# A fused layer kernel in which the WKV sums move to VectorE, the shared chunks are fetched singly and the token exchange stands two units later

## The chip, the cores and the metric

The kernel is one program on one core of a Trainium2 chip. The core has TensorE (matrix products, writes PSUM), VectorE, ScalarE (activation functions from tables), GpSimd, and SyncE (SP), which here only issues DMAs. Each engine runs its own stream of instructions in order; semaphores connect them. The metric is the device time of one execution in microseconds (us).

## What is computed

Two layers, each an attention substitute and a mixture of experts, each added to x (8 sequences of 128 tokens, 256 features). The first substitute is a long convolution, the second the WKV recurrence; what the change touches lies in the second layer's WKV and in the first mixture, beside which it runs.

```python
def _wkv(time_decay, time_first, k, v):
    w, u = -jnp.exp(time_decay), time_first
    def step(carry, kv_t):
        aa, bb, pp = carry
        kt, vt = kv_t
        ww = u + kt
        q = jnp.maximum(pp, ww)
        e1, e2 = jnp.exp(pp - q), jnp.exp(ww - q)
        y_t = (e1 * aa + e2 * vt) / (e1 * bb + e2)
        q2 = jnp.maximum(pp + w, kt)
        e1b, e2b = jnp.exp(pp + w - q2), jnp.exp(kt - q2)
        return (e1b * aa + e2b * vt, e1b * bb + e2b, q2), y_t
    ...
x = x + _L0_xattn_ref(ctx, ctx, _layernorm(x), ssm_kernel, D, 8)
x = x + _L0_ffn_ref(_layernorm(x), gate_w, w1, w2, shared_w1, shared_w2)      # 16 experts, 6 chosen, + shared
x = x + _L1_xattn_ref(8, 128, 256, time_decay, time_first, _layernorm(x), ctx)  # _wkv over time
x = x + _L1_ffn_ref(_layernorm(x), w_norm, w_router, w_gate, w_up, w_down,      # 32 experts, 4 chosen,
                    sw_gate, sw_up, sw_down, w_shared_gate)                     # 128 places each, + shared
```

## The kernel before

**Stages.** The convolution takes the first 75 us or so. Then comes one long block. Its first part is a loop over "units" n: units 0 to 24 are the 25 chunks of 128 hidden rows of the first mixture for the first half of the batch (4 sequences, 512 tokens), units 25 to 49 the same chunks for the second half, units 50 to 55 and 56 to 61 the six shared chunks of the second layer's mixture for the two halves (NCH = 25, NSC = 6, NUB = 50, NU = 62). Then come the 32 experts of the second layer, with rows gathered and scattered through DRAM.

**One unit.** SP loads the chunk's weights (load_chunk, 384 KB, four buffers WRAW). ScalarE rounds it to WHI (round_chunk), VectorE (from unit 3 on) or GpSimd takes the remainder WLO (chunk_rest); precision comes from three products of rounded parts and remainders. For units 25 and later the remainder isn't computed again: SP has stored it to low_parts (store_low), and GpSimd's queue loads it (load_low). TensorE makes gate and up (gate_up(n), 12 matmuls of 512 columns), ScalarE the SiLU (silu_step), GpSimd multiplies by the router's factors (weighted; their rows are spread by SP from DRAM, L625), VectorE multiplies with up (hidden), ScalarE rounds (round_hidden), VectorE takes the remainder (hidden_rest), and TensorE makes the down product (down(n-2), 12 matmuls of 256 columns) behind gate_up(n).

**Order.** Nothing is scheduled: each engine's stream is written out by hand, with `if n == ...` for the work between the units. The remainders of the six shared chunks of the second layer are made in the loop by separate_round (ScalarE, units 6, 8, ...), separate_rest (VectorE, units 7, 9, ...) and a store by SP (units 9, 11, ...); their raw form comes by one DMA to TRAW, a view of the area AREA. AREA holds WKV's tiles later.

**WKV of a half h (u = 2h and 2h+1, its two groups of 128 channels).** The maxima come from a scan (gaps), the four factors from ScalarE's exponentials (raised, factors). Then weights_sum(u) multiplies by the values and scans the denominator's sum BB; values_sum(u) scans the numerator's sum AA and multiplies VE; the two parts are added to EE and VE. For the first half VectorE adds (both_parts); for the second TensorE does so in PSUM with the identity (denominator, numerator, accumulate; L1537, L1538). The reciprocal is exp(-ln(den)) on ScalarE (reciprocals, L851 and L854) with a correction step on VectorE (correction, quotient, L1152 to L1161). TensorE transposes the result back to tokens (tokens_out, L1558), VectorE adds it to x (add_pairs, L1168), takes statistics (half_statistics, d_variance), normalises (d_input, d_normal), TensorE transposes (d_features) and multiplies by the router (router), and VectorE selects experts (largest, choose, select), with softmax_powers on ScalarE in the middle.

**Around the second half.** TensorE's stream behind the loop is gate_up(50) ... down(52), denominator(2), gate_up(55), down(53), denominator(3), down(54), down(55), numerator(2), numerator(3), tokens_out(1), d_features(1), router(1), gate_up(56), gate_up(57), down(56), queue_counts (L1585, L1586), and so on. ScalarE's reciprocals(1) stand behind the SiLUs of units 54 and 55 and the rounding of chunks 56 and 57. VectorE's positions() waits for queue_counts. An activation needs its table in ScalarE; a table load is placed by the compiler where the next function isn't in the present table, 27 of them in the trace.

## Time and profile before

| | us |
|---|---|
| median of 3 runs | 549.15 (547.79 to 550.0) |
| profiled execution, its own time | 546.0 |
| its span, first to last instruction | 544.3 |
| TensorE busy | 440.1 |
| VectorE busy | 356.8 |
| ScalarE busy | 258.2 |
| loop over units 0 to 49, first SiLU of unit 0 to that of unit 50 | 90.1 to 319.7 |
| second half's WKV, to its tokens' addition | 341.3 to 365.3 |
| first gather of experts' rows | 421.0 |

In a row of a timeline stand the start in us from the span's start, the duration, the engine, the line, the operation and its tiles; the bracket gives how long the engine idled before it and what it waited for. SPq, POOLq, DVEq are the queues or sequencers of the engines. A granted clock (PEclk) of 1.00 is 2.4 GHz for TensorE, 0.50 is 1.2 GHz. SiLU n is the instruction of L806 of unit n: unit 4 at 105.92, unit 8 at 129.19.

### The profile page before, as it was taken

The numbers are of one execution on the slowest core, as the hardware profiler recorded it, in microseconds if no ns is written. First come the engines' busy times: TensorE is split into PE (matmuls) and PEld (weight loads), VectorE is DVE, ScalarE is ACT, GpSimd is POOL, SyncE is SP. The second block draws the span as 40 slices with busy tenths as digits, with TensorE's granted clock in tenths as the row PEclk, the third lists the DMA queues.
The fourth block names the chain that finished last, engine by engine and source line by source line (L and its number), as shares of the span: only waits on it lengthen the run. The fifth ranks groups of instructions, "written<-read, shape, count | busy, mean of one in ns | idle before, by whom it ended". The sixth has DMA issues, their size and how long they took to land.

```text
span 544.3 us, 7120 instructions
## 1 busy us (share of the span) xinstructions
PE 440.1 (81%) x2300; PEld 362.8 (67%) x2300; DVE 356.8 (66%) x612; ACT 258.2 (47%) x458; POOL 216.2 (40%) x211
## 2 busy tenths in 40 slices
PE   0899729979999999999879999765889697898800
PEld 0544327868888888888768978534678596787700
DVE  4899974628877746558678568746677475555434
ACT  1311044525555446687827549732422386776600
POOL 3499621114223331444334620003000777775443
PEclk9999857979999999999999999885899699998955
DMA  8870020698899997778678764253000579999392
GB/s 296 284 273 0 1 58 1 208 401 285 280 307 315 278 299 209 217 215 249 192 232 250 205 205 123 65 153 125 1 0 2 153 250 283 291 293 286 100 313 80
DMA packets 43165, 105.85 MB, mean 194 GB/s; under 512 B 5986, under 2 KB 13291, under 8 KB 42168
## 3 DMA queue, kind: packets, MB, share of 16 engines
q1 hardware_dynamic: 33864, 82.52, 47.2%
q0 software_dynamic: 8400, 22.67, 14.1%
q8 instruction: 19, 0.31, 0.2%
q10 hardware_dynamic: 864, 0.19, 0.2%
q14 instruction: 18, 0.15, 0.1%
HBM read 82.90 MB, written 22.74 MB: 194 GB/s over the span
## 4 chain that ended last, share of the span: by engine, by line
PE 44%; DVE 12%; DMA 11%; ACT 9%; issue 8%; POOL 1%; SPq 1%; DVEq 0%; ACTq 0%; POOLq 0%
PE PS L1481 21%; PE PS L1500 11%; DMA y_rows<-AREA,DST 7%; PE PS L1617 3%; PE PS L1639 2%; DMA WRAW<-in_wall 2%; DVE HLO L1037 2%; ACT HHI L812 1%; DVE HF L1030 1%; DVE X L1444 1%; ACT WHI L790 1%; DMA ROWS<-y_rows 1%; PE PS L1577 1%; PE PS L1510 1%; ACT L806 1%
## 5 line engine op out<-in xcount | busy, mean ns | idle before, releaser
L1037 DVE TENSOR_TENSOR HLO<-HF,HHI 128x512 fp32r<-128x512 f32 x62 | 69.1, 1114 | 69.2 <-ACT HHI L812 66.0
L1481 PE MATMUL PS<-XHI,WHI 128*128 128x512 f32 x248 | 102.2, 412 | 3.6 <-DVE WLO L1052 3.6
L720 POOL TENSOR_TENSOR MIX<-SGF,MIX 128x512 f32<-128x512 f32 x44 | 58.8, 1335 | 112.9 <-ACT SGF L806 76.5
L1481 PE MATMUL PS<-XLO,WHI 128*128 128x512 f32 x248 | 100.2, 404 | 0.0
L1481 PE MATMUL PS<-XHI,WLO 128*128 128x512 f32 x248 | 99.4, 401 | 0.0
L806 ACT ACTIVATE SGF<-PS 128x512 f32<-128x512 f32 x62 | 37.0, 597 | 112.7 <-PE PS L1481 112.6
L1500 PE MATMUL PS<-WHI,HHI 128*128 128x256 f32 x248 | 71.9, 290 | 8.3 <-DVE HLO L1037 8.3
L1500 PE MATMUL PS<-WLO,HHI 128*128 128x256 f32 x248 | 70.2, 283 | 0.0
L1500 PE MATMUL PS<-WHI,HLO 128*128 128x256 f32 x248 | 70.2, 283 | 0.0
L1481 PEld LDWEIGHTS PS<-XHI,WHI 128*128 128x128 f32 x248 | 48.9, 197 | 13.1 <-DVE WLO L1052 3.8
L1500 PEld LDWEIGHTS PS<-WHI,HHI 128*128 128x128 f32 x248 | 47.5, 192 | 13.5 <-DVE HLO L1037 11.4
L731 POOL DMA_INDIRECT AREA<-xn_rows,SRC x32 | 34.7, 1086 | 53.6 <-DVEq L1288 44.1
L1481 PEld LDWEIGHTS PS<-XHI,WLO 128*128 128x128 f32 x248 | 48.4, 195 | 10.9
L790 ACT ACTIVATE WHI<-WRAW 128x768 fp32r<-128x768 f32 x62 | 51.6, 836 | 7.7 <-DMA WRAW<-in_wall 7.7
L1481 PEld LDWEIGHTS PS<-XLO,WHI 128*128 128x128 f32 x248 | 48.9, 197 | 8.7 <-issue 0.5
L1500 PEld LDWEIGHTS PS<-WLO,HHI 128*128 128x128 f32 x248 | 47.5, 191 | 1.9 <-issue 0.2
L1500 PEld LDWEIGHTS PS<-WHI,HLO 128*128 128x128 f32 x248 | 47.4, 191 | 0.0
L713 POOL DMA_DIRECT2D WLO<-low_parts x37 | 21.1, 572 | 61.5 <-PE PS L1500 60.3
L812 ACT ACTIVATE HHI<-HF 128x512 fp32r<-128x512 f32 x62 | 38.7, 624 | 10.0 <-DVE HF L1030 9.9
L1639 PE MATMUL PS<-MIX,AT 88*128 88x256 f32 x128 | 34.6, 393 | 9.7 <-ACT AT L883 9.7
L737 POOL DMA_INDIRECT y_rows<-AREA,DST x32 | 33.9, 1058 | 19.8 <-ACT AREA L911 11.8
L310 POOL TENSOR_TENSOR KV<-ROWS 128x1024 f32<-128x1024 f32 x16 | 30.8, 1944 | 15.4 <-PE PS L411 8.1
(214 smaller groups left out, 811.5 us busy)
## 6 DMA issues: line engine op xcount, KB each, us to landing
WRAW<-in_wall SPq DMA_DIRECT2D x62, 384.0 KB, 4.5
WLO<-low_parts POOLq DMA_DIRECT2D x37, 384.0 KB, 4.5
W<-in_w SPq DMA_DIRECT2D x16, 704.0 KB, 5.6
low_parts<-WLO SPq DMA_DIRECT2D x25, 384.0 KB, 4.1
MIX<-in_w SPq DMA_DIRECT2D x8, 704.0 KB
y_rows<-ZR SPq DMA_DIRECT2D x16, 256.0 KB, 9.1
MIX<-cw_rows SPq DMA_DIRECT2D x16, 256.0 KB, 5.2
ROWS<-y_rows SPq DMA_DIRECT2D x3, 1024.0 KB, 6.0
```

Of the source, the lines that this page charges most:

```text
L310: nc.gpsimd.tensor_tensor(KV[:, h % KVR, :, :, :], c.rearrange("p n (i o) -> p n i o", o=1).broadcast_to([P, KT * NB, HD, HD]), c.rearrang ...
L713: nc.gpsimd.dma_start(WLO[:, n % WLR, :], low_dram[source(n)]).then_inc(low_in[n % WLR], 16)
L720: nc.gpsimd.tensor_tensor(SGW[:, n % 2, :], SGF[:, n % 2, :], CWB[:, x % CWR, :], ALU.mult).then_inc(f_weighted, 1)
L731: nc.gpsimd.indirect_dma_start(XG[:, j % GR, :], None, xn_dram, bass.IndirectOffsetOnAxis(ap=SRC[:, j:j + 1], axis=0)).then_inc(gathered[j ...
L737: nc.gpsimd.indirect_dma_start(y_dram, bass.IndirectOffsetOnAxis(ap=DST[:, j:j + 1], axis=0), Y[:, j % RING, :], None, bounds_check=K1 * N ...
L790: nc.scalar.activation(WHI[:, n % WCH, :], WRAW[:, n % RAW, :], ACT.Copy).then_inc(w_rounded, 1)
L806: nc.scalar.activation(SGF[:, n % 2, :], PS[:, b_gate + n % 2, :], ACT.Silu).then_inc(f_silu, 1)
L812: nc.scalar.activation(HHI[:, n % 3, :], HF[:, n % 2, :], ACT.Copy).then_inc(f_hhi, 1)
L1037: nc.vector.tensor_tensor(HLO[:, n % 3, :], HF[:, n % 2, :], HHI[:, n % 3, :].bitcast(F32), ALU.subtract).then_inc(f_hlo, 1)
L1481: last = nc.tensor.matmul(PS[:, bank, :], low(w, n)[:, col:col + P], a[:, k, half(h), :].rearrange("p b t -> p (b t)"), start=(m == 0), st ...
L1500: last = nc.tensor.matmul(out_, a[:, n % 3, t * P:(t + 1) * P], low(w, n)[:, KT * 2 * P:], start=(c == 0 and t % 2 == 0 and m == 0), stop= ...
L1639: last = nc.tensor.matmul(PS[:, b_dn + j % 2, 0:C], AT[:, j % 2, k, :], W2_1[:, j % WR2, k, :], start=(k == 0), stop=(k == 1))
```

## The change

It has four parts.

1. The raw shared chunks come by six DMAs of 384 KB, one per chunk, issued by SP in units 2, 4, ... 12 behind the unit's load_chunk, each with a semaphore of its own (t_raw[c]). Before, one DMA of 2304 KB stood ahead of the loop. separate_round, separate_rest and their stores move two units back (8, 9 and 11 on).
2. WKV: denominator(u) and numerator(u) are now VectorE's for both halves. In the first half they stand at units 34, 36 and 37, 38. TensorE's accumulations are gone, and with them the semaphores for them; correction and quotient read SBUF for both halves.
3. ScalarE: reciprocals(h), which took both logarithms and then both exponentials, becomes reciprocal(u), a logarithm and its exponential, behind a named load of a table that has both. In the second half the load stands behind the rounding of chunk 55; softmax_powers(0), raised, factors and reciprocal(2), reciprocal(3) follow without another load. SiLU 54 stands behind all of these.
4. The first half's tokens and all that follows them stand two units later (correction and quotient one unit); largest(0) and choose(0) move from units 47 and 49 into the second half's stretch. In the second half VectorE's correction and quotient stand ahead of hidden(54) and hidden(55), TensorE's tokens_out(1) ahead of down(54), and queue_counts ahead of down(56). GpSimd's memset and plain(0) move from units 45 and 47 to 47 and 49.

```diff
@@ -638,7 +638,6 @@
                 sp.wait_ge(f_cwrow, 16)
                 for n in range(NSH, NSH + 2):
                     spread(n)
-                sp.dma_start(TRAW[:, :, :], wall[:, NCH:NCH + NSC, :]).then_inc(t_raw, 16)
                 store_low(0)
                 store_low(1)
                 for n in range(NU):
@@ -648,8 +647,11 @@
                         store_low(n + 2)
                     if n + RAW + 2 < NU:
                         load_chunk(n + RAW + 2)
-                    if n in range(9, 9 + 2 * NSC, 2):
-                        c = (n - 9) // 2
+                    if n in range(2, 2 + 2 * NSC, 2):
+                        c = (n - 2) // 2
+                        sp.dma_start(TRAW[:, c, :], wall[:, NCH + c, :]).then_inc(t_raw[c], 16)
+                    if n in range(11, 11 + 2 * NSC, 2):
+                        c = (n - 11) // 2
                         sp.wait_ge(t_lo, c + 1)
                         sp.dma_start(low_dram[NCH + c], TLO[:, c % 2, :]).then_inc(t_out[c % 2], 16)
                     if NUB + 4 <= n < NUB + 4 + WR2 // 4:
@@ -658,7 +660,7 @@
                         sp.wait_ge(f_weighted, NR)
                         sp.dma_start(W2_1[:, 4 * q:4 * q + 4, :, :],
                                      w2_1[:, 4 * q:4 * q + 4, :, :]).then_inc(ring_w2[q], 16)
-                    if n == 45:
+                    if n == 47:
                         rows_out(0)
                 rows_out(1)
...
@@ -844,14 +845,11 @@
                     nc.scalar.activation(EE[:, u % KT, :, 1:], EE[:, u % KT, :, 1:], ACT.Exp, bias=TOPS[:, 0:1],
                                          scale=-1.0).then_inc(c_exp, 1)
 
-                def reciprocals(h):
-                    for u in (2 * h, 2 * h + 1):
-                        act.wait_ge(c_den[h], u % KT + 1)
-                        den = side(u) if h else unit(EE, u)
-                        nc.scalar.activation(unit(GUESS, u), den, ACT.Ln).then_inc(c_ln, 1)
-                    for u in (2 * h, 2 * h + 1):
-                        act.wait_ge(c_ln, u + 1)
-                        nc.scalar.activation(unit(GUESS, u), unit(GUESS, u), ACT.Exp, scale=-1.0).then_inc(c_guess, 1)
+                def reciprocal(u):
+                    act.wait_ge(c_den, u + 1)
+                    nc.scalar.activation(unit(GUESS, u), unit(EE, u), ACT.Ln).then_inc(c_ln, 1)
+                    act.wait_ge(c_ln, u + 1)
+                    nc.scalar.activation(unit(GUESS, u), unit(GUESS, u), ACT.Exp, scale=-1.0).then_inc(c_guess, 1)
 
                 def d_features_out(h):
                     for k in range(KT):
...
@@ -951,15 +949,15 @@
                         raised(1)
                         factors(1)
                     if n == 38:
-                        reciprocals(0)
-                    if n == 43:
+                        nc.scalar.preload_act_table_set("natural_log_exp_and_others")
+                        reciprocal(0)
+                        reciprocal(1)
+                    if n == 45:
                         d_deviation(0)
-                    if n == 45:
+                    if n == 47:
                         d_features_out(0)
-                    if n == 46:
+                    if n == 49:
                         logits_out(0)
-                    if n == 48:
-                        softmax_powers(0)
                 for n in (50, 51):
                     silu_step(n)
                     round_hidden(n - 1)
@@ -976,17 +974,20 @@
                 gap_parts(3)
                 round_hidden(53)
                 round_chunk(55)
+                nc.scalar.preload_act_table_set("natural_log_exp_and_others")
+                softmax_powers(0)
                 raised(2)
                 factors(2)
                 raised(3)
                 factors(3)
+                reciprocal(2)
+                reciprocal(3)
                 silu_step(54)
                 silu_step(55)
                 round_hidden(54)
                 round_hidden(55)
                 round_chunk(56)
                 round_chunk(57)
-                reciprocals(1)
                 d_deviation(1)
                 d_features_out(1)
                 logits_out(1)
...
@@ -1131,32 +1132,28 @@
                     nc.vector.tensor_tensor_scan(unit(BB, u), unit(E1B, u), unit(E2B, u), 0.0,
                                                  ALU.mult, ALU.add).then_inc(c_bb, 1)
 
-                def values_sum(u):
-                    v_do(nc.vector.tensor_tensor_scan(unit(AA, u), unit(E1B, u), unit(VB, u), 0.0, ALU.mult, ALU.add))
+                def denominator(u):
                     dve.wait_ge(c_exp, 3 * u + 3)
                     v_link(nc.vector.tensor_tensor(VE[:, u % KT, :, :], EE[:, u % KT, :, :], values(u), ALU.mult))
-                    nc.vector.engine_nop().then_inc(c_ve, 1)
-
-                def both_parts(u):
-
                     dve.wait_ge(c_bb, u + 1)
                     nc.vector.tensor_tensor(EE[:, u % KT, :, 1:], EE[:, u % KT, :, 1:], BB[:, u % KT, :, 0:P - 1],
-                                            ALU.add).then_inc(c_den[0], 1)
+                                            ALU.add).then_inc(c_den, 1)
+
+                def numerator(u):
+                    v_link(nc.vector.tensor_tensor_scan(unit(AA, u), unit(E1B, u), unit(VB, u), 0.0, ALU.mult, ALU.add))
                     nc.vector.tensor_tensor(VE[:, u % KT, :, 1:], VE[:, u % KT, :, 1:], AA[:, u % KT, :, 0:P - 1],
-                                            ALU.add).then_inc(c_num[0], 1)
+                                            ALU.add).then_inc(c_num, 1)
 
                 def correction(u):
 
                     dve.wait_ge(c_guess, u + 1)
-                    den = side(u) if u // KT else unit(EE, u)
-                    nc.vector.scalar_tensor_tensor(unit(TT, u), den, -1.0, unit(GUESS, u),
+                    nc.vector.scalar_tensor_tensor(unit(TT, u), unit(EE, u), -1.0, unit(GUESS, u),
                                                    ALU.mult, ALU.mult).then_inc(c_tt, 1)
 
                 def quotient(u):
 
-                    dve.wait_ge(c_num[u // KT], u % KT + 1)
-                    num = side(u) if u // KT else unit(VE, u)
-                    v_link(nc.vector.tensor_tensor(unit(AA, u), num, unit(GUESS, u), ALU.mult))
+                    dve.wait_ge(c_num, u + 1)
+                    v_link(nc.vector.tensor_tensor(unit(AA, u), unit(VE, u), unit(GUESS, u), ALU.mult))
                     dve.wait_ge(c_tt, u + 1)
                     nc.vector.scalar_tensor_tensor(unit(YF, u), unit(TT, u), 2.0, unit(AA, u),
                                                    ALU.add, ALU.mult).then_inc(c_y, 1)
...
@@ -1386,19 +1381,22 @@
                 excess(2)
                 excess(3)
                 hidden_rest(53)
+                choose(0)
                 select(0)
                 weights_sum(2)
-                values_sum(2)
+                denominator(2)
                 weights_sum(3)
-                values_sum(3)
+                denominator(3)
+                numerator(2)
+                numerator(3)
+                correction(2)
+                correction(3)
+                quotient(2)
+                quotient(3)
                 hidden(54)
                 hidden(55)
                 hidden_rest(54)
                 hidden_rest(55)
-                correction(2)
-                correction(3)
-                quotient(2)
-                quotient(3)
                 add_pairs(1)
                 half_statistics(1, c_added)
                 d_variance(1)
...
@@ -1669,21 +1651,17 @@
                 down(51)
                 gate_up(54)
                 down(52)
-                denominator(2)
                 gate_up(55)
                 down(53)
-                denominator(3)
+                tokens_out(1)
                 down(54)
                 down(55)
-                numerator(2)
-                numerator(3)
-                tokens_out(1)
                 d_features(1)
                 router(1)
                 gate_up(56)
                 gate_up(57)
+                queue_counts()
                 down(56)
-                queue_counts()
                 gate_up(58)
                 down(57)
                 gate_up(59)
```

Three places as rows of the built programs, each engine's instructions in their order:

SP ahead of the loop and in its first units, before (AREA is TRAW, MIX the factor rows):

```order
L625 DMA MIX<-cw_rows 80x512
L641 DMA AREA<-in_wall 128x4608
L617 DMA low_parts<-WLO 128x768 x3
L613 DMA WRAW<-in_wall 128x768
L617 DMA low_parts<-WLO 128x768
L613 DMA WRAW<-in_wall 128x768
L617 DMA low_parts<-WLO 128x768
L613 DMA WRAW<-in_wall 128x768
L625 DMA MIX<-cw_rows 96x512
```

The same after:

```order
L625 DMA MIX<-cw_rows 80x512
L617 DMA low_parts<-WLO 128x768 x3
L613 DMA WRAW<-in_wall 128x768
L617 DMA low_parts<-WLO 128x768
L613 DMA WRAW<-in_wall 128x768
L617 DMA low_parts<-WLO 128x768
L613 DMA WRAW<-in_wall 128x768
L652 DMA AREA<-in_wall 128x768
L625 DMA MIX<-cw_rows 96x512
```

The fetch of 4608 columns is gone from ahead of the stores and of chunk 6; one of 768 columns stands behind chunk 8.

TensorE at the counts (L1585, L1586 before; L1567, L1568 after), before:

```order
L1500 MATMUL PS<-WHI,HHI 128x256
L1500 MATMUL PS<-WLO,HHI 128x256
L1500 MATMUL PS<-WHI,HLO 128x256
L1585 MATMUL PS<-SEL,UPPER 128x256
L1586 MATMUL PS<-SEL,ONES 128x256
L1481 MATMUL PS<-XHI,WHI 128x512
```

After:

```order
L1479 MATMUL PS<-XHI,WHI 128x512
L1479 MATMUL PS<-XLO,WHI 128x512
L1479 MATMUL PS<-XHI,WLO 128x512
L1567 MATMUL PS<-SEL,UPPER 128x256
L1568 MATMUL PS<-SEL,ONES 128x256
L1498 MATMUL PS<-WHI,HHI 128x256
```

The counts stand ahead of down(56) and not behind it.

VectorE's second half, from the scan of the second group on, before (L1152 is the correction):

```order
L1130 TENSOR_TENSOR AREA<-AREA,ROWS 128x512
L1131 SCALAR_TENSOR_TENSOR AREA<-AREA 128x512
L1135 SCALAR_TENSOR_TENSOR AREA<-AREA 128x512
L1137 TENSOR_TENSOR AREA<-AREA,ROWS 128x512
L1138 ISA
L1030 TENSOR_TENSOR HF<-SGF,PS 128x512 x2
L1037 TENSOR_TENSOR HLO<-HF,HHI 128x512 x2
L1152 SCALAR_TENSOR_TENSOR AREA<-PS,AREA 128x512 x2
L1159 TENSOR_TENSOR AREA<-PS,AREA 128x512
```

After (L1150 is the correction):

```order
L1131 TENSOR_TENSOR AREA<-AREA,ROWS 128x512
L1132 SCALAR_TENSOR_TENSOR AREA<-AREA 128x512
L1137 TENSOR_TENSOR AREA<-AREA,ROWS 128x512
L1139 TENSOR_TENSOR AREA<-AREA 128x4x127
L1143 SCALAR_TENSOR_TENSOR AREA<-AREA 128x512
L1144 TENSOR_TENSOR AREA<-AREA 128x4x127
L1143 SCALAR_TENSOR_TENSOR AREA<-AREA 128x512
L1144 TENSOR_TENSOR AREA<-AREA 128x4x127
L1150 SCALAR_TENSOR_TENSOR AREA<-AREA 128x512 x2
L1156 TENSOR_TENSOR AREA<-AREA 128x512
```

The scans of the numerators (L1135 before, L1143 after) moved behind both denominators, an addition each for denominator (L1139) and numerator (L1144) came in, and the hidden products and remainders of units 54 and 55 (L1030, L1037) no longer stand ahead of the correction.

## Rows read from the trace of the kernel before

**Rows 1.** The page's first part: busy us (share of the span) and instructions.
```profile
PE 440.1 (81%) x2300; PEld 362.8 (67%) x2300; DVE 356.8 (66%) x612; ACT 258.2 (47%) x458; POOL 216.2 (40%) x211
```

**Rows 2.** Windows, TensorE: stretch, its us, PE busy (instructions), PEclk, DMA share, GB/s.
```profile
116.00:120.00 4.00, 3.57 (x8) 0.50 1.01 393
...
128.00:132.00 4.00, 4.00 (x24) 1.00 0.87 284
...
381.00:383.00 2.00, 2.00 (x6) 0.50 0.00 0
```

**Rows 3.** Timeline, ScalarE, units 4 to 8: start, us, instruction [idle before <-releaser].
```profile
105.92 0.60 ACT L806 ACTIVATE SGF<-PS 128x512 f32<-128x512 f32 x1 [2.33 <-PE PS L1481]
...
114.54 0.84 ACT L790 ACTIVATE WHI<-WRAW 128x768 fp32r<-128x768 f32 x1 [7.50 <-DMA WRAW<-in_wall]
...
125.01 0.60 ACT L806 ACTIVATE SGF<-PS 128x512 f32<-128x512 f32 x1 [0.82 <-PE PS L1481]
...
129.19 0.60 ACT L806 ACTIVATE SGF<-PS 128x512 f32<-128x512 f32 x1 [2.33 <-PE PS L1481]
```

**Rows 4.** DMA issues: out<-in, queue, count, KB each, median us to landing.
```profile
WRAW<-in_wall SPq DMA_DIRECT2D x62, 384.0 KB, 4.5
...
AREA<-in_wall SPq DMA_DIRECT2D x1, 2304.0 KB, 10.2
```

**Rows 5.** Timeline, ScalarE, reciprocals of the first half (unit 38).
```profile
263.75 1.28 ACT L854 ACT_TABLE_LOAD   x1
265.04 1.16 ACT L854 ACTIVATE AREA<-AREA 128x512 f32<-128x512 f32 x2
```

**Rows 6.** Timeline, TensorE: idle time ahead of it in units 40, 41 and 49.
```profile
270.07 0.39 PE L1500 MATMUL PS<-WHI,HHI 128*128 128x256 f32 x1 [1.39 <-DVE HLO L1037]
...
277.36 1.09 PE L1558 MATMUL PS<-IDENT,AREA 128*128 128x128 f32 x8 [2.84 <-DVE AREA L1161]
...
316.56 0.38 PE L1500 MATMUL PS<-WHI,HHI 128*128 128x256 f32 x1 [0.54 <-DVE HLO L1037]
```

**Rows 7.** Timeline, ScalarE: softmax of the first half; rounding of chunk 55.
```profile
312.25 0.31 ACT L870 ACTIVATE EX<-SH 128x128 f32<-128x128 f32 x1
...
312.47 0.19 ACT L871 ACTIVATE SIG<-LG 128x4 f32<-128x4 f32 x1
...
337.35 0.83 ACT L790 ACTIVATE WHI<-WRAW 128x768 fp32r<-128x768 f32 x1
```

**Rows 8.** Timeline, VectorE: unit 41; choose(0); select(0); second half's first and last step.
```profile
274.33 1.65 DVE L1161 SCALAR_TENSOR_TENSOR AREA<-AREA 128x512 f32<-128x512 f32 x1
...
317.03 0.28 DVE L1219 TENSOR_REDUCE MX<-EX 128x4 f32<-128x128 f32 x1
...
318.73 0.28 DVE L1229 TENSOR_TENSOR EQ<-PR,M 128x128 f32<-128x128 f32 x1
...
338.08 0.28 DVE L1234 TENSOR_REDUCE MX<-GT 128x4 f32<-128x128 f32 x1
...
339.92 0.42 DVE L1243 TENSOR_TENSOR_SCAN RK<-RES,SEL 128x128 f32<-128x128 f32 x1
...
341.28 0.69 DVE L1130 TENSOR_TENSOR AREA<-AREA,ROWS 128x512 f32<-128x512 f32 x1 [0.94 <-ACT AREA L842]
...
365.31 1.29 DVE L1168 TENSOR_TENSOR X<-PS,X 128x512 f32<-128x512 f32 x2 [0.75 <-PE PS L1558]
```

**Rows 9.** Groups by line, VectorE, 341 to 365.2: out<-in xcount | busy us, mean ns | idle.
```profile
L1131 DVE TENSOR_TENSOR_SCAN AREA<-AREA 128x512 f32<-128x512 f32 x2 | 2.5, 1225 | 0.1
...
L1161 DVE SCALAR_TENSOR_TENSOR AREA<-AREA 128x512 f32<-128x512 f32 x2 | 1.4, 692 | 0.1
...
L1137 DVE TENSOR_TENSOR AREA<-AREA,ROWS 128x512 f32<-128x512 f32 x2 | 1.3, 666 | 0.0
```

**Rows 10.** Timeline, TensorE's down(56) and VectorE's copy of the counts.
```profile
389.15 0.39 PE L1500 MATMUL PS<-WHI,HHI 128*128 128x256 f32 x1 [1.38 <-DVE HLO L1037]
...
391.73 0.43 DVE L1249 COPY TOT<-PS 128x256 f32<-128x256 f32 x1 [2.64 <-PE PS L1586]
```

70 lines of the change are left out of this document (27 added, 43 removed).

## The prediction

> **What bounds the kernel now.** I read the busy shares first: TensorE is busy 440.1 of 544.3 us, VectorE 356.8 and ScalarE 258.2 [rows 1], so a microsecond is worth something only where TensorE waits or is slowed. Then I read TensorE's timeline for idle time in front of its instructions, and at each such place the timeline of the engine it waits for. In the long loop over 50 units a unit without trouble takes 4.18 us from one SiLU to the next (125.01 to 129.19 [rows 3]), and TensorE is busy 4.00 of 4.00 us there (128 to 132 [rows 2]). So the loop runs at TensorE's pace, and ScalarE, VectorE, GpSimd and the DMA queues have slack of one to several units. Outside of that pace there are four kinds of places, and the change touches all of them: a starved stretch at the start of the loop [rows 3], three short waits between units 38 and 49 [rows 6], the WKV of the second half of the batch, in which VectorE and ScalarE form a chain and TensorE has little to do [rows 8], and the counting for the router's queues [rows 10].
>
> **Term 1: the shared chunks are fetched one by one.** The removed instruction is one DMA of 2304 KB that took 10.2 us to land; the chunk loads of the loop, of 384 KB, take 4.5 us in the median [rows 4]. It stood ahead of chunk 6 in SP's queue, and ScalarE waited 7.50 us for that chunk (114.54 [rows 3]); after the wait TensorE had 0.50 of its clock for 116 to 120, although DMA ran at 393 GB/s and was full [rows 2]. From SiLU 4 to SiLU 7 it is 125.01 - 105.92 = 19.09 us, against 3 x 4.18 = 12.54: **6.55 us lost** [rows 3]. The change issues six DMAs of 384 KB in its place, in units 2, 4, ... 12, each behind the unit's chunk load. The 2.36 MB thus leave the place ahead of chunk 6. What remains ahead of it are three stores of 384 KB and the factor rows; at 393 GB/s [rows 2] three stores and the chunk itself are 1.57 MB, or 4.0 us (an estimate), about one unit; a miss of 1 us is caught, as TensorE uses that chunk a unit after ScalarE has rounded it. The bytes do not vanish. In units 2 to 12 two units now move two chunk loads, two stores of remainders, one shared chunk (5 x 0.393 MB) and about 2 x 0.262 MB of factor rows, 2.49 MB in 8.36 us, 298 GB/s. That is what units 9 to 19 moved before, when they stored the shared remainders in the same rhythm, and there TensorE did not wait: 284 GB/s at a share of 0.87 for 128 to 132 [rows 2] would be 326 GB/s at full share. Units 11 and 12 now carry a fetch and a store; the four chunk buffers cover that. The waits for the fetches stand on ScalarE two units later than before (units 8 to 18), six units after their issue, so they cost nothing. I take 6.5; bounds 0 and 6.55.
>
> **Term 2: one table for logarithm and exponential in unit 38.** Before, ScalarE loads a table for the logarithm, one for the exponential (1.28 us, 263.75 [rows 5]) and one for SiLU before SiLU 39, and all wait behind it; TensorE then waits 1.39 us for a hidden remainder (270.07 [rows 6]). One load goes. Each exponential now follows its own logarithm and must wait for it, for which no row gives a price; between 0 and one more table's worth I take 0.2, since two dependent steps lose only the overlap of neighbouring instructions. Gain 1.1, bounds 0 and 1.39. In the trace the exponential starts at 265.04, 1.29 us after its load began, so a load costs 1.28 and no more [rows 5]. The Trainium skill (ScalarE: Activation LUTs, What ACT_TABLE_LOAD costs) adds a drain of about 1.38 us to each load, and says that logarithm and exponential have a common set, so that one load serves both; this trace has a load of its own for the exponential, and no drain behind it. By the page's 2.66 us this term would be capped by the wait, 1.39, and the sum 0.3 larger.
>
> **Term 3: tokens two units later.** TensorE transposes the first half's WKV output in unit 41 and waits 2.84 us there for the quotients, which VectorE computes in unit 40 (277.36 [rows 6]). Now corrections and quotients stand one unit later (40, 41), the transposes two later (43), so VectorE has at least one unit of 4.18 us more, which is over 2.84. The sums move as well: numerators go to units 37 and 38, and VectorE has as much work as before. Everything behind (statistics, normalisation, features, router) moves by two units in unchanged mutual order, on TensorE, ScalarE, VectorE, GpSimd and SP's row store. On GpSimd the additions of plain(0) move from unit 47 to 49; queued behind them is the load of unit 53's remainder, which is wanted three units later. Gain **2.84**, bounds 0 and 2.84. The softmax of the first half leaves unit 48 with its two table loads; the wait of 0.54 us at 316.56 [rows 6] goes. Gain **0.5**.
>
> **Term 4: the second half's WKV wholly on VectorE.** Before: from the first value product at 341.28 to the addition of the tokens at 365.31 it is 24.03 us [rows 8], in which VectorE hands denominators and numerators to TensorE and back. After, step by step. ScalarE is through with chunk 55 at 337.35 + 0.83 = 338.2; a load of 1.28, 0.31 and 0.19 for the softmax powers, with the overlap seen there, give 339.9 [rows 7]. VectorE is free at 338.08 but choose(0) waits for those; choose(0) takes 317.03 to 318.73 + 0.28, 1.98 us; select(0) 338.08 to 339.92 + 0.42, 2.26 us [rows 8]. The first value product starts at 339.9 + 1.98 + 2.26 = 344.1, **2.9 later** than before. Then, per unit, two scans (1.225), three products or additions without scalar (0.666) and four operations of 0.69: 2.45 + 2.0 + 2.76 = 7.21, for two units 14.4 us [rows 9]; the added two denominators and two numerators are in it. ScalarE's logarithms and exponentials (0.6 each, as the SiLU of the same size [rows 3]) run beside the numerators: the last denominator stands 5 us ahead of the first correction. Quotients ready: 358.5. VectorE now does both hidden products and remainders of units 54 and 55 before it adds tokens, three operations of 0.69 and one of ScalarE's of 0.6 in a row, 2.7 us; TensorE's transposes (1.09, [rows 6], or twice that at the half clock) are hidden under it. The addition starts at 361.2 instead of 365.31: gain **4.1**. TensorE's eight accumulations disappear, but it gains nothing by itself: it waits some 14 us for the quotients, and the downs 54 and 55 stand behind the transposes. A unit's 12 matmuls of 512 columns and 12 of 256 take 4.18, so the 24 of 256 columns take an estimated 2.8 us, 5.6 at the half clock, and end before d_normal(1) needs a bank or add_shared(0) its sum. Bounds: 4.1 - 4 if the operations run apart from each other with an extra 0.2 each for 18 of them, 4.1 + 4 if TensorE, now busy shortly before the router, finds the full clock there; 381 to 383 was at 0.50 though busy for all of 2.00 us [rows 2], so each 2 us of such work would shrink to 1.
>
> **Term 5: counts ahead of down(56).** VectorE idles 2.64 us until the counts arrive at 391.73. TensorE idles 1.38 us ahead of down(56) at 389.15 and does the counts behind it [rows 10]. Down(56) is a third of a unit, 1.4 us, so the counts take 391.73 - 389.15 - 1.4 = 1.2. Now they stand first: TensorE is free at 387.8, so they end at 389.0, before VectorE is free, at 391.73 - 2.64 = 389.1. Gain **2.6**, bounds 1.4 and 2.64; down(56) is late by nothing, down(57) waits for VectorE as before.
>
> **Sum.** 6.5 + 1.1 + 2.8 + 0.5 + 4.1 + 2.6 = 17.6 us. All five lie one behind another, and what follows the tables (experts) is not touched. The profiled execution took 546.0 us around its span of 544.3, so 528.4; it lay 3.15 below the median of 549.15, which gives **531.5** for the median.
>
> **Rivals.** (A) The starvation only moves: stores, chunks and factor rows fill the queue for 10 us at 393 GB/s, and the pieces delay the factor rows behind them. Against it: one unit of slack on each. Price 6.5, time 538. (B) The second half gains nothing: a wait for ScalarE appears among the denominators, or TensorE, idle for 14 us where it was idle in pieces, starts cold and makes add_shared(0) and the router wait. For it: full dependence on one engine. Price 4 to 6, time 536 to 538. (C) Contention: the quotients of the first half again run beside GpSimd's products, where such an operation took 1.65 us (274.33) and not the 0.69 it takes alone [rows 8, 9]; four such excesses of 0.96 reach into unit 42, and the 2.84 come back, 534.5. The Trainium skill (SBUF — State Buffer, SBUF: two separate sides) has a VectorE operation with two SBUF inputs and a GpSimd operation exclude each other for a whole instruction; the 1.65 agrees with it. (D) The waits are mere shadows of others and the change does little: 546. (E) **Slower**: DMA cannot carry units 2 to 12. Now 298 GB/s are asked; every pair of units is bound by DMA below that, and at 200 GB/s takes 12.5 instead of 8.4 us, 4.1 x 5.5 = 22.5 over eleven units, more than the 17.6 won: 554. It decides from 2.49 MB in 11.6 us on, 215 GB/s. Against it stand 284 and 393 GB/s [rows 2].
>
> **How the numbers follow.** Forecast 0.64 (527 to 534.5), A 0.11, B 0.12, C 0.05, D 0.04, E 0.04. Two in ten may be left out: the range from 526.5 to 538.5 takes in A, B, C and the bounds of term 4. About 0.5%, 2.7 us, is what a measurement of this kernel can tell from no change: faster by more 0.92, within 0.04, slower 0.04.
>
> **What would show it.** Right: SiLU 4 to SiLU 7 in about 12.6 us, no idle of ScalarE over 1 us for a chunk; 22 table loads instead of 27; no wait ahead of the token transposes of the first half and about 14 us ahead of those of the second; the first value product of the second half about 2.9 us later, the token addition 4 us earlier, relative to chunk 55's rounding; VectorE's idle ahead of the counts' copy under 0.5. Wrong: a unit interval over 4.3 us in units 5 to 14, a wait of VectorE for ScalarE before a correction, a granted clock of 0.50 for longer than before behind the transposes, or an expert phase longer than now.

## The result, and the profile of the changed kernel

| | before | changed |
|---|---|---|
| median, us | 548.47 (545.14 to 550.0, 4 runs) | 527.61 (525.16 to 528.53, 4 runs) |
| profiled execution, its span | 546.0, 544.3 | 528.53, 526.5 |

The ratio is 0.9621, with a 95% interval from 0.9564 to 0.9677: the changed kernel is faster by 3.8%. The forecast was 531.5 with a range from 526.5 to 538.5; the time lies 3.9 us below the forecast, inside the range and near its lower end. The first part of the changed kernel's page, to be read against [rows 1]:

```profile
PE 428.1 (81%) x2284; PEld 358.4 (68%) x2284; DVE 355.8 (68%) x616; ACT 251.7 (48%) x453; POOL 217.4 (41%) x211
```

TensorE has 16 instructions fewer, the second half's sums, and 12.0 us less busy time, in which less time at the half clock is included; VectorE has taken the sums over and is still not busier.

The start of the long loop, first ScalarE's timeline (SiLU 4, the round of chunk 6, SiLU 7; SiLU is now L807), then TensorE's, then TensorE's windows (as in [rows 2]), then the DMA issues:

```profile
107.40 0.60 ACT L807 ACTIVATE SGF<-PS 128x512 f32<-128x512 f32 x1 [2.33 <-PE PS L1479]
110.31 0.85 ACT L792 ACTIVATE WHI<-WRAW 128x768 fp32r<-128x768 f32 x1 [1.80 <-DMA WRAW<-in_wall]
...
121.43 0.60 ACT L807 ACTIVATE SGF<-PS 128x512 f32<-128x512 f32 x1 [1.22 <-PE PS L1479]
```
```profile
119.73 0.50 PE L1479 MATMUL PS<-XHI,WHI 128*128 128x512 f32 x1 [1.23 <-DVE WLO L1053]
```
```profile
112.00:116.00 4.00, 4.00 (x24) 1.00 1.03 361
116.00:120.00 4.00, 2.77 (x18) 1.00 1.03 406
```
```profile
WRAW<-in_wall SPq DMA_DIRECT2D x62, 384.0 KB, 4.8
...
AREA<-in_wall SPq DMA_DIRECT2D x6, 384.0 KB, 6.4
```

ScalarE's wait for a chunk shrank from 7.50 us [rows 3] to 1.80, and SiLU 4 to SiLU 7 takes 14.03 us instead of 19.09. It isn't 12.54: DMA is still full (shares of 1.03), and TensorE waits 1.23 us at 119.73 for a weight remainder. All of the loss lies between SiLU 6 and SiLU 7, 5.67 us where a unit takes 4.18. That remainder came late because VectorE stood at a factor row: GpSimd's product and VectorE's next operation waited 7.38 and 4.70 us, and the remainder is queued right behind them. (The view names SiLU 5 as the releaser of the 7.38, but that had ended at 112.18. Besides it the product waits for its factor row and for an older use of its buffer, and in e9 below the view names the row's transfer, MIX<-cw_rows, for the same wait.) The rows of GpSimd and of VectorE:

```profile
116.74 1.29 POOL L722 TENSOR_TENSOR MIX<-SGF,MIX 128x512 f32<-128x512 f32 x1 [7.38 <-ACT SGF L807]
```
```profile
118.12 0.69 DVE L1031 TENSOR_TENSOR HF<-MIX,PS 128x512 f32<-128x512 f32 x1 [4.70 <-POOL MIX L722]
118.73 0.95 DVE L1053 TENSOR_TENSOR WLO<-WRAW,WHI 128x768 fp32r<-128x768 f32 x1
```

The reciprocals of the first half on ScalarE, answering to [rows 5]: one load, then each exponential behind its own logarithm.

```profile
257.37 1.28 ACT L952 ACT_TABLE_LOAD   x1
258.66 0.63 ACT L850 ACTIVATE AREA<-AREA 128x512 f32<-128x512 f32 x1
259.33 0.63 ACT L852 ACTIVATE AREA<-AREA 128x512 f32<-128x512 f32 x1
...
261.16 1.28 ACT L807 ACT_TABLE_LOAD   x1
```

The token transposes of both halves on TensorE, answering to [rows 6], with no wait for the first half and 13.61 us for the second (of whose eight the row counts the first three):

```profile
277.68 1.03 PE L1540 MATMUL PS<-IDENT,AREA 128*128 128x128 f32 x8
...
349.31 0.90 PE L1540 MATMUL PS<-IDENT,AREA 128*128 128x128 f32 x3 [13.61 <-DVE AREA L1158]
```

VectorE, answering to [rows 8]: the last quotient of the first half, the wait for the softmax ahead of choose(0), the first value product of the second half, its last quotient, the addition of the tokens, and the copy of the counts [rows 10]:

```profile
273.24 1.67 DVE L1158 SCALAR_TENSOR_TENSOR AREA<-AREA 128x512 f32<-128x512 f32 x1
...
331.07 0.29 DVE L1216 TENSOR_REDUCE MX<-EX 128x4 f32<-128x128 f32 x1 [1.76 <-ACT SIG L869]
...
335.29 0.67 DVE L1131 TENSOR_TENSOR AREA<-AREA,ROWS 128x512 f32<-128x512 f32 x1
...
348.56 0.69 DVE L1158 SCALAR_TENSOR_TENSOR AREA<-AREA 128x512 f32<-128x512 f32 x1
...
351.76 1.28 DVE L1165 TENSOR_TENSOR X<-PS,X 128x512 f32<-128x512 f32 x2
...
374.13 0.42 DVE L1246 COPY TOT<-PS 128x256 f32<-128x256 f32 x1
```

From the first value product to the last quotient's end it is 13.96 us, without a gap: VectorE is the only bound there. The copy of the counts waits for nothing; before it waited 2.64 us. The trace has 22 table loads, as forecast, where it had 27.

### The profile page after: what moved, and what is told of

Its sections match the earlier page's. It is cut to its first block, busy times and chain, and to the rows that moved or that the text cites. A ratio compares the mean times of both kernels' runs of the same rounds, so it can differ in the third digit from the quotient of the medians.

```text
span 526.5 us, 7093 instructions
## 1 busy us (share of the span) xinstructions
PE 428.1 (81%) x2284; PEld 358.4 (68%) x2284; DVE 355.8 (68%) x616; ACT 251.7 (48%) x453; POOL 217.4 (41%) x211
## 3 DMA queue, kind: packets, MB, share of 16 engines
q0 software_dynamic: 8400, 22.67, 14.4%
## 4 chain that ended last, share of the span: by engine, by line
PE 47%; DVE 13%; DMA 10%; ACT 6%; issue 6%; SPq 2%; POOL 2%; DVEq 0%; ACTq 0%; POOLq 0%
PE PS L1479 23%; PE PS L1498 13%; DMA y_rows<-AREA,DST 7%; PE PS L1599 3%; PE PS L1621 2%; DVE HLO L1038 1%; DVE X L1442 1%; PE PS L1508 1%; ACT HHI L813 1%; DMA MIX<-cw_rows 1%; DVE HF L1031 1%; DMA ROWS<-y_rows 1%; POOL AREA L733 1%; PE PS L1559 1%; DVE ROWS L167 1%
## 5 line engine op out<-in xcount | busy, mean ns | idle before, releaser
L1038 DVE TENSOR_TENSOR HLO<-HF,HHI 128x512 fp32r<-128x512 f32 x62 | 66.7, 1078 | 66.2 <-ACT HHI L813 65.0
L1479 PE MATMUL PS<-XHI,WHI 128*128 128x512 f32 x248 | 98.8, 399 | 1.2 <-DVE WLO L1053 1.2
L1479 PE MATMUL PS<-XLO,WHI 128*128 128x512 f32 x248 | 98.1, 396 | 0.0
L1479 PE MATMUL PS<-XHI,WLO 128*128 128x512 f32 x248 | 97.5, 393 | 0.0
L807 ACT ACTIVATE SGF<-PS 128x512 f32<-128x512 f32 x62 | 36.9, 597 | 106.6 <-PE PS L1479 106.5
L1479 PEld LDWEIGHTS PS<-XHI,WHI 128*128 128x128 f32 x248 | 47.6, 192 | 9.9 <-DVE WLO L1053 1.4
L1479 PEld LDWEIGHTS PS<-XHI,WLO 128*128 128x128 f32 x248 | 47.2, 190 | 10.4
L1479 PEld LDWEIGHTS PS<-XLO,WHI 128*128 128x128 f32 x248 | 47.5, 192 | 7.8
L1290 DVE TENSOR_TENSOR WLO<-W,WHI 128x704 fp32r<-128x704 f32 x32 | 28.6, 894 | 13.2 <-ACT WHI L893 13.1
```

The lines of the kernel that those rows point to most:

```text
L807: nc.scalar.activation(SGF[:, n % 2, :], PS[:, b_gate + n % 2, :], ACT.Silu).then_inc(f_silu, 1)
L1038: nc.vector.tensor_tensor(HLO[:, n % 3, :], HF[:, n % 2, :], HHI[:, n % 3, :].bitcast(F32), ALU.subtract).then_inc(f_hlo, 1)
L1290: nc.vector.tensor_tensor(expert_part(WLO, e), W1_1[:, e % WR, :, :], expert_part(WHI, e).bitcast(F32), ALU.subtract).then_inc(w_lo, 1)
L1479: last = nc.tensor.matmul(PS[:, bank, :], low(w, n)[:, col:col + P], a[:, k, half(h), :].rearrange("p b t -> p (b t)"), start=(m == 0), st ...
```

## The experiments

Single runs of one kernel differ by 2 to 6 us, more than most edits here are worth, while the intervals between fixed instructions repeat to 0.03 us wherever DMA and clock don't play in. So each edit is read from such intervals in its one profiled execution, and the median is only a control. SiLU n is n counted in ScalarE's timeline; "add" is the start of the second half's token addition on VectorE. All in us; the last two columns are the median and its ratio to the kernel before, with the interval (the median of before is the one beside e9 to e12).

| kernel | SiLU 4 to 7 | 38 to 39 | 39 to 50 | 53 to add | add to 61 | median | ratio |
|---|---|---|---|---|---|---|---|
| before | 19.09 | 8.51 | 52.17 | 31.87 | 46.94 | 547.66 | 1 |
| changed | 14.03 | 6.96 | 48.41 | 27.19 | 42.88 | 527.61 | 0.962 (0.956 to 0.968) |
| changed, again (e12) | 14.43 | 6.96 | 48.44 | 27.19 | 42.93 | 529.33 | 0.968 (0.965 to 0.971) |
| e1 | **18.96** | 6.96 | 48.41 | 27.19 | 44.16 | 533.41 | 0.976 (0.970 to 0.981) |
| e2 | **13.00** | 6.96 | 48.42 | 27.18 | 43.29 | 526.30 | 0.964 (0.958 to 0.971) |
| e3 | 14.28 | 6.96 | **52.99** | 27.20 | 44.04 | 533.23 | 0.974 (0.967 to 0.981) |
| e4 | 13.73 | 6.96 | 48.43 | 27.19 | **47.46** | 530.01 | 0.968 (0.963 to 0.974) |
| e5 | 13.45 | **8.10** | 48.41 | 27.20 | 44.19 | 530.52 | 0.969 (0.964 to 0.974) |
| e6 | 12.83 | 6.96 | 48.42 | **27.19** | 43.70 | 526.51 | 0.967 (0.960 to 0.974) |
| e7 | 14.42 | 6.96 | 48.41 | **26.45** | 43.17 | 528.34 | 0.967 (0.963 to 0.972) |
| e8 | 13.53 | 6.96 | 48.41 | **24.65** | 43.12 | 525.21 | 0.961 (0.956 to 0.965) |
| e9 | 13.18 | 6.96 | 48.42 | **24.66** | 43.13 | 525.14 | 0.959 (0.956 to 0.962) |
| e10 | 13.93 | 6.97 | 48.42 | **28.48** | 43.93 | 530.48 | 0.968 (0.964 to 0.971) |
| e11 | 12.54 | 6.96 | 48.42 | **23.62** | 43.76 | 524.03 | 0.958 (0.956 to 0.961) |

Bold is the column of the edit's own place. No edit shows in another column, but two columns move by themselves: SiLU 4 to 7 with the pieces where the change put them lies between 12.83 and 14.43 (DMA is full there), and add to SiLU 61 between 42.88 and 44.19 (TensorE's clock, below). Outside of the columns, too, two stretches move whatever the edit: SiLU 3 comes between 101.1 and 104.1 us, and what follows SiLU 61 takes 129.8 to 136.5. All experiments are edits of the changed kernel. Kernels that ran on one chip share the runs of the kernel before: e1 to e4, e5 to e8, and e9 to e12.

**e1: one fetch of the shared chunks again.**
```diff
+                sp.dma_start(TRAW[:, :, :], wall[:, NCH:NCH + NSC, :]).then_inc(t_raw[0], 16)
                 store_low(0)
...
-                    if n in range(2, 2 + 2 * NSC, 2):
-                        c = (n - 2) // 2
-                        sp.dma_start(TRAW[:, c, :], wall[:, NCH + c, :]).then_inc(t_raw[c], 16)
...
-                    act.wait_ge(t_raw[c], 16)
+                    act.wait_ge(t_raw[0], 16)
```


> The changed kernel with one part undone: the six shared chunks come again by one DMA of 2304 KB ahead of the loop. Theory (the single fetch starves chunk 6, and the rest of the gain is elsewhere): SiLU 4 to SiLU 7 goes from 14.03 us back to about 19.1, ScalarE waits about 7 us for a chunk, the time is 5.1 us above the changed kernel, about 532.7, and everything behind unit 8 keeps its intervals. Rival (the start's gain was only the shadow of another wait, or of a different clock): under 2 us, about 529.

SiLU 4 to 7 takes 18.96 us, 4.93 more; nothing else in the loop moves. In ScalarE's timeline, then in TensorE's, the old waits are back, and in TensorE's windows the half clock behind them:

```profile
114.06 0.84 ACT L790 ACTIVATE WHI<-WRAW 128x768 fp32r<-128x768 f32 x1 [7.25 <-DMA WRAW<-in_wall]
```
```profile
115.95 0.80 PE L1477 MATMUL PS<-XHI,WHI 128*128 128x512 f32 x1 [3.32 <-DVE WLO L1051]
```
```profile
114.00:116.00 2.00, 0.05 (x1) 0.83 1.03 416
116.00:120.00 4.00, 4.00 (x10) 0.50 1.04 385
```

The wait itself is 3.32 us; the rest comes from the clock, since in 116 to 120 TensorE is busy throughout and gets 10 instructions done instead of 24. So the one large fetch is the cause of the starvation, and the fetch by pieces is worth 4.9.

**e2: the pieces three units later**, in units 5, 7, ... 15.
```diff
-                    if n in range(2, 2 + 2 * NSC, 2):
-                        c = (n - 2) // 2
+                    if n in range(5, 5 + 2 * NSC, 2):
+                        c = (n - 5) // 2
```


> The changed kernel with the six fetches in units 5, 7, ... 15 and not 2, 4, ... 12; the rounding of each stays where it is, three units behind its fetch. Theory (1.5 us of the old stall are left because the first pieces stand ahead of unit 5's factor rows in the full queue, so that GpSimd's product, VectorE's and the remainder of chunk 7 are late): SiLU 4 to SiLU 7 falls from 14.03 to about 12.6, TensorE's wait of 1.23 us ahead of gate_up(7) goes, time 1.4 us under the changed kernel. Rival (stores, chunks and factor rows fill the queue by themselves): 14.0 as now, no gain, or a new wait for a late piece in units 8 to 10.

SiLU 4 to 7 takes 13.00 us here, 13.18 and 12.54 in e9 and e11, which have the same edit: 12.9 in the mean of three, against 13.9 in the mean of the nine profiled kernels that fetch from unit 2 on (12.83 to 14.43). TensorE's wait for the remainder is 0.18 us instead of 1.23. The pieces that stand among the factor rows of units 4 to 6 explain about 1 of the 1.5 us that remained; the scatter between executions of the same order is as large, so one pair of runs wouldn't have shown it.

**e3: the first half's quotients, tokens and all behind them earlier again.** The numerators stay at units 37 and 38.
```diff
-                    if n == 40:
+                    if n == 39:
                         correction(0)
...
-                    if n == 41:
+                    if n == 40:
                         quotient(0)
...
-                    if n == 43:
+                    if n == 41:
                         tokens_out(0)
...
```


> The changed kernel with the first half's exchange at its old units: correction 39, quotient 40, tokens and addition 41, statistics 42, normalisation 43 and 44, features 45, router 46, and all that belongs to them on GpSimd and SP. Theory (TensorE waited for quotients that VectorE computes in the unit before): the wait ahead of the transposes is back with 2 to 3 us, time 2 to 3 us above the changed kernel. As the one table now brings the reciprocals 1.3 us earlier and numerators stand later, I take 2.5. Rival (the wait went with the earlier reciprocals, not with the two units): under 0.5.

SiLU 39 to 50 takes 4.58 us more. TensorE's timeline shows the same wait as before to a hundredth (2.84 in [rows 6]), and its windows what came behind:

```profile
273.38 1.09 PE L1540 MATMUL PS<-IDENT,AREA 128*128 128x128 f32 x8 [2.85 <-DVE AREA L1158]
```
```profile
272.00:274.00 2.00, 0.62 (x6) 1.00 1.06 311
274.00:276.00 2.00, 2.00 (x14) 0.64 0.67 192
276.00:278.00 2.00, 2.00 (x9) 0.50 0.00 1
278.00:280.00 2.00, 2.00 (x10) 1.00 0.74 195
```

The wait is the 2.85 that the prediction priced. The other 1.7 is a drop of the granted clock: 0.36 x 2 + 0.50 x 2 us. In the kernel before the same wait ended at 277.36, and the windows 278 to 292 there all stand at 1.00. SiLU 41 to 42, the unit of the wait, takes 8.12 us there and 9.65 here, against 5.06 for the transposes' unit in the changed kernel: the same wait cost 3.1 us once and 4.6 the other time.

**e4: the counts behind down(56) again.**
```diff
-                queue_counts()
                 down(56)
+                queue_counts()
```


> The changed kernel with queue_counts behind down(56) again. Theory: VectorE idles about 2.6 us ahead of its copy of the counts, SiLU 61 is 2.6 us later than in the changed kernel, time 2.6 us above it. Rival (the 4.0 us gained between SiLU 56 and SiLU 59 come from TensorE's clock, which rose earlier, not from the order): under 1.

From the hidden product of unit 56 to the copy of the counts it is 6.70 us, against 3.95 in the changed kernel and 6.89 before, so the copy is 2.75 later. VectorE's timeline, then TensorE's, then TensorE's windows:

```profile
377.37 0.42 DVE L1246 COPY TOT<-PS 128x256 f32<-128x256 f32 x1 [2.65 <-PE PS L1568]
```
```profile
382.82 0.39 PE L1498 MATMUL PS<-WHI,HHI 128*128 128x256 f32 x1 [2.74 <-DVE HLO L1038]
```
```profile
383.00:385.00 2.00, 2.00 (x11) 0.55 0.04 8
385.00:387.00 2.00, 2.00 (x8) 0.59 0.00 0
```

The second row is down(57). In the changed kernel the wait there is 0.88 us, 1.86 less. Copy and table of the queues stand on VectorE ahead of the remainder that down(57) needs: this is how the late counts reach TensorE, and not a second loss. Add to SiLU 61 grows by more than the 2.75, by 3.3 to 4.6 against the others. The windows show why: right behind the wait the granted clock fell, which cost 0.45 x 2 + 0.41 x 2 = 1.7 us. The kernel before has the same wait of 2.74 at 397.19, and its windows from 397 to 403 stand at 1.00. Without the drop 45.7 is left, 2.6 more than the 43.16 of e7, in which the full clock comes back at the same distance from the addition (17.6 us in both).

**e5: logarithms and exponentials of unit 38 grouped, with a table each.**
```diff
-                        nc.scalar.preload_act_table_set("natural_log_exp_and_others")
-                        reciprocal(0)
-                        reciprocal(1)
+                        reciprocals(0)
...
```


> The changed kernel with unit 38's reciprocals as before: both logarithms, then both exponentials, each kind with its own table. Theory: SiLU 38 to SiLU 39 goes from 6.96 back to 8.5 us, TensorE waits about 1.4 us ahead of a down product in unit 40, time 1.4 to 1.5 us above the changed kernel. Rival (VectorE's lighter units 34 to 38 brought the gain): no wait of TensorE, under 0.5.

SiLU 38 to 39 takes 8.10 us, 1.14 more: about one load of 1.28 less what the grouped pairs gain by overlap. ScalarE's timeline has 258.44 + 1.16 and 260.90 + 1.15, 2.31 us for the four, against 2.50 one behind another in the changed kernel.

```profile
257.14 1.28 ACT L857 ACT_TABLE_LOAD   x1
258.44 1.16 ACT L857 ACTIVATE AREA<-AREA 128x512 f32<-128x512 f32 x2
259.61 1.28 ACT L860 ACT_TABLE_LOAD   x1
260.90 1.15 ACT L860 ACTIVATE AREA<-AREA 128x512 f32<-128x512 f32 x2
```

The next activation starts 1.30 and 1.29 us after the load's start. The Trainium skill (ScalarE: Activation LUTs, What ACT_TABLE_LOAD costs) adds a drain of about 1.38 us to the load, 2.66 in all; an estimate from that figure is a loss of 2.66 - 0.19 = 2.5 us in this kernel. It lost 1.14, so the trace doesn't bear the drain out.

**e6: the same in the second half**, where it makes two loads more, also with no preload ahead of the softmax.
```diff
-                nc.scalar.preload_act_table_set("natural_log_exp_and_others")
                 softmax_powers(0)
...
-                reciprocal(2)
-                reciprocal(3)
+                reciprocals(1)
...
```


> The changed kernel with three tables in the second half's stretch (exponential, logarithm, exponential) and both logarithms ahead of both exponentials; the place of each step is kept. Two loads of 1.28 us more on ScalarE. Theory (VectorE's chain of products and scans sets the second half, and ScalarE has over 2 us of slack there): the addition of the tokens comes within 0.3 us of where it was, time the same as the changed kernel within 0.5. Rival (the gain of the second half comes from the tables): 2 to 2.6 us above it.

SiLU 53 to the addition takes 27.19 us, as in the changed kernel. ScalarE waits there for VectorE's denominators anyway (2.99 and 1.87 us in the changed kernel), and the loads fit into the waits. The single table, the third part of the change, is worth 1.14 us in unit 38 and nothing in the second half.

**e7: the second half's sums on TensorE again**, all else as in the changed kernel. TensorE does them in a row; in the kernel before denominator(3) stood behind gate_up(55) and down(53), and the numerators behind down(54) and down(55).
```diff
                 gate_up(55)
                 down(53)
+                denominator(2)
+                denominator(3)
+                numerator(2)
+                numerator(3)
                 tokens_out(1)
...
```


> The changed kernel, but the second half's denominators and numerators are made by TensorE in PSUM again, in a row ahead of the token transposes; order and tables otherwise as changed. VectorE saves four additions, 2.7 us. Theory (what helped in the second half is that nothing goes back and forth any more): TensorE starts cold, each accumulation takes 1 to 1.9 us and the numerators wait for the corrections, so the addition of the tokens comes 1 to 3 us later than in the changed kernel. Rival (the order of the steps and the one table did it, the place of the sums does not matter or costs): it comes 0 to 2.5 us earlier.

It is 0.74 us **shorter** to the addition, 26.45. VectorE is rid of four additions of 0.69 us and waits, in exchange, once for 1.47 and once for 0.29; its timeline:

```profile
345.69 0.69 DVE L1163 TENSOR_TENSOR AREA<-PS,AREA 128x512 f32<-128x512 f32 x1 [1.47 <-PE PS L1543]
...
347.40 0.69 DVE L1163 TENSOR_TENSOR AREA<-PS,AREA 128x512 f32<-128x512 f32 x1 [0.29 <-PE PS L1543]
```

So the sums of the second half on VectorE, a part that the change is named for, cost 0.7 us against the same sums in a row on TensorE. TensorE had its full clock for them: the windows from 341 to 349 stand at 1.00, and the numerators took 1 us per bank, as in e11. What they cost in the kernel before is another question, taken up below. (In this kernel's profiled execution the experts behind SiLU 61 took 136.5 us, against 131.9 in the changed kernel's, so its span of 531.0 says nothing of the edit.)

**e8: choose(0) and select(0) out of the way**, behind d_normal(1), where VectorE waits for DMA and TensorE.
```diff
                 hidden_rest(53)
-                choose(0)
-                select(0)
...
                 d_normal(1)
-                add_shared(0)
+                choose(0)
                 d_features_rest(1)
+                select(0)
                 largest(1)
+                add_shared(0)
```


> The changed kernel with choose(0) and select(0) taken out from ahead of the second half's first value product: choose(0) stands behind d_normal(1), select(0) behind d_features_rest(1), where VectorE idles for TensorE's transposes and router, and add_shared(0) behind largest(1). Theory (VectorE's chain sets the second half, and the first half's selection delays it by 2.9 us): the first value product comes 2.9 us earlier, the addition of the tokens too, 0.5 of it is given back at add_shared(0), time 2.4 us under the changed kernel. Rival (ScalarE's factors come no earlier, or the selection is as dear behind): under 0.5.

The addition comes 2.54 us earlier, and behind it nothing is lost (43.12, within what this column does by itself). The first value product now waits for ScalarE's exponentials alone:

```profile
332.08 0.69 DVE L1131 TENSOR_TENSOR AREA<-AREA,ROWS 128x512 f32<-128x512 f32 x1 [3.42 <-ACT AREA L843]
```

**e9: e2 and e8 together.**

> The changed kernel with two edits of e2 and e8 together: the shared pieces fetched in units 5, 7, ... 15, and choose(0) and select(0) of the first half moved behind d_normal(1), where VectorE waited. Theory (both stretches lie one behind the other, nothing is shared): SiLU 4 to SiLU 7 takes 13.0 us (14.03 in the changed kernel), SiLU 53 to the addition of the second half's tokens 24.65 us (27.19); 1.0 + 2.5 less, so about 524 us against 527.6. Rival (the seconds won in front of the router are lost again behind it, because the router's queue counting then waits for select(0)): addition to counts' copy grows from 22.4 to 24 us or more and the time stays at 526 us.

13.18 and 24.66 us, the sum of both; 525.14 us, against 529.33 for the changed kernel on the same chip. The loss behind the addition didn't come. GpSimd's wait of unit 5 is 6.54 us here, and the view names DMA MIX<-cw_rows for it.

**e10: VectorE's order of before in the second half**, hidden products ahead of the corrections.
```diff
+                hidden(54)
+                hidden(55)
+                hidden_rest(54)
+                hidden_rest(55)
                 correction(2)
...
                 quotient(3)
-                hidden(54)
-                hidden(55)
-                hidden_rest(54)
-                hidden_rest(55)
```


> The changed kernel with one edit: VectorE does hidden(54), hidden(55) and their remainders ahead of the corrections and quotients of the second half, as the kernel before did; the sums stay on VectorE. Theory (what won in the second half is the order: four operations of 0.69 us stand behind the quotients, where TensorE's transposes hide under them): the addition of tokens comes 28.9 to 30.0 us after SiLU 53 instead of 27.19, TensorE's wait ahead of the transposes grows from 13.6 to about 16.3 us, time about 529.5 to 530.5. Rival (the gain came from the sums on VectorE): 27.2 to 27.5 us after SiLU 53, and no change of the time.

28.48 us, 1.29 more than the changed kernel: between the two expectations (27.2 to 27.5, and from 28.9 on). TensorE's wait grows to 16.21 us as expected, but the addition comes only 1.21 us after VectorE runs out of work, since it starts on the first bank of the transposes while the others still run. VectorE's order matters, by 1.3 and not by 2.

```profile
351.84 1.97 PE L1540 MATMUL PS<-IDENT,AREA 128*128 128x128 f32 x8 [16.21 <-DVE AREA L1158]
```

**e11: e9, the sums on TensorE (e7), and the softmax's two exponentials behind factors(3).**
```diff
-                softmax_powers(0)
                 raised(2)
...
                 factors(3)
+                softmax_powers(0)
...
```


> The kernel of e9 with two more edits: the sums of the second half on TensorE, as in e7, and softmax_powers(0) on ScalarE behind factors(3) instead of ahead of raised(2). Theory (e7 showed that the sums cost 0.74 us more on VectorE, and with choose(0) away VectorE waits 3.42 us for ScalarE, of which 0.5 are the two exponentials of the softmax): SiLU 53 to the addition 24.65 - 0.74 - 0.5 = 23.4 us, time 1.2 below e9, about 522.8. Rival (TensorE's accumulations, cold at half the clock, become the bound once VectorE starts sooner): 24.0 us or more, no difference from e9.

23.62 us to the addition (23.4 expected), 1.04 less than e9. TensorE waits 1.51 us ahead of the transposes, which follow its own numerators. 524.03 us, the lowest median of all, 5.3 below the changed kernel on the same chip (ratios 0.958, 0.956 to 0.961, and 0.968, 0.965 to 0.971). Against e9 the intervals of the ratios overlap; there only SiLU 53 to the addition tells the two apart.

**e12: the changed kernel unedited.**

> The changed kernel itself, unedited, beside the other three on one chip, to compare them with it and to see how far the landmarks repeat: all theories expect 527.6 us within 2, SiLU 53 to the addition 27.19 us, addition to counts' copy 22.4 within 1, and SiLU 4 to SiLU 7 between 13.0 and 14.4 us.

529.33 us, and the intervals of the table's third row: in the stretches without DMA or clock they repeat to 0.03 us, in SiLU 4 to 7 to 0.4.

## Why the prediction was right, and where not

The span fell by 17.8 us where 17.6 were forecast, and the profiled execution took 528.53 us where the forecast had 528.4 for it. That the sum fits so well is luck: the five stretches gained 19.1 us together, 1.3 of them by the moment at which TensorE's clock came back, and the start, up to SiLU 3, took 1.5 longer. Neither belongs to the change: SiLU 3 comes 3 us earlier or later in these kernels whatever the edit. What missed by 3.9 us is the last step, which added 3.15 to reach the median: the profiled execution of before lies 2.5 below the median of its runs (548.47), that of the changed kernel 0.9 above its own. How one execution lies in the scatter of its kernel can't be carried over to another kernel.

| term | forecast | from before to changed | undone alone |
|---|---|---|---|
| 1, shared chunks | 6.5 (0 to 6.55) | 5.06 | 4.93 |
| 2, one table in unit 38 | 1.1 | 1.55 | 1.14 |
| 3, tokens, and softmax out of unit 48 | 3.3 | 3.76 | 4.58 (tokens), 1.7 of it clock; the softmax not undone |
| 4, second half's WKV | 4.1 | 4.68 | by parts, below |
| 5, counts first | 2.6 | 4.06, of which 2.8 at an equal clock | 2.75 at the copy |

- **Term 1 was too large by 1.4 to 1.6.** The step that failed is "one unit of slack on each" in rival A. Term 1 took 6.5, almost its upper bound, and counted the factor rows as bytes only. The slack was counted for the weight chunks, which it saved (1.80 us of ScalarE's wait never reached TensorE), but not for the factor rows: these are wanted by GpSimd, then by VectorE, and VectorE's queue holds the weight remainder of two units later behind them. A wait on a side input stopped the main chain. The pieces take 6.4 us to land in the median, against 4.8 of a chunk in the same kernel. So the forecast and rival A were both partly right, 5.0 to 1.5. Of the prediction's signs of being wrong one appeared, a unit of over 4.3 us (5.67), and none of the other three. Rival E is refuted: DMA carried 361 to 406 GB/s where 298 were asked.
- **Term 2 was right** in its size: 1.28 less 0.19 for the lost overlap (0.2 was assumed). The further 0.4 of the comparison before and after isn't the table's: e5 keeps it with two tables, and TensorE's wait there is 0.98, not 1.39. In the kernel before ScalarE waited 0.30 us for VectorE's hidden product ahead of these tables, and no longer does.
- **Term 3** had the wait right (2.84 and 2.85). Undoing it cost 1.7 more by a clock drop that the kernel before didn't have. The wait of 0.54 went with the softmax. Rival C is refuted in its effect, not in its premise: the last quotient again took 1.67 us beside a product of GpSimd (273.24 above) instead of 0.69, but ended 2.8 us ahead of the transposes, where the unit won by the move hid it. The Trainium skill's rule (SBUF — State Buffer, SBUF: two separate sides), that a VectorE operation with two SBUF inputs and a GpSimd operation exclude each other for a whole instruction, agrees with the 1.67; it just isn't on the path any more.
- **Term 4 had nearly the right sum, without having found the old loss.** Each step of the forecast's path holds: first value product 6.68 us behind the remainder of unit 53 instead of 3.80, 2.9 later as forecast; 13.96 us for the chain where 14.4 were forecast; 2.5 from its end to the addition where 2.7 were. Rival B is refuted by the same chain, in which VectorE waits for nothing. For the old loss the prediction has only one number, 24.03 us, "in which VectorE hands denominators and numerators to TensorE and back". VectorE idled for 9.65 of them. First ScalarE's timeline of the kernel before, then VectorE's, then TensorE's and a window of its clock:

```profile
352.62 1.28 ACT L851 ACT_TABLE_LOAD   x1
353.92 1.09 ACT L851 ACTIVATE AREA<-PS 128x512 f32<-128x512 f32 x2
355.02 1.28 ACT L854 ACT_TABLE_LOAD   x1
356.32 1.15 ACT L854 ACTIVATE AREA<-AREA 128x512 f32<-128x512 f32 x2
```
```profile
356.98 1.29 DVE L1152 SCALAR_TENSOR_TENSOR AREA<-PS,AREA 128x512 f32<-128x512 f32 x2 [5.11 <-ACT AREA L854]
...
361.43 0.69 DVE L1159 TENSOR_TENSOR AREA<-PS,AREA 128x512 f32<-128x512 f32 x1 [3.17 <-PE PS L1538]
```
```profile
351.87 1.01 PE L1538 MATMUL PS<-AREA,IDENT 128*128 128x508 f32 x2
...
357.72 1.99 PE L1537 MATMUL PS<-AREA,IDENT 128*128 128x512 f32 x2 [1.97 <-DVE AREA L1152]
```
```profile
359.00:361.00 2.00, 2.00 (x3) 0.50 0.77 226
```

  ScalarE did two SiLUs and four roundings before it turned to the reciprocals, and VectorE waited 5.11 us for them, then 3.17 for numerators that TensorE could start only after the corrections. In balance: e10 gives 1.29 to VectorE's order, e7 takes 0.74 for the sums, e8 takes 2.54 for choose(0) and select(0) in front, e6 gives nothing to the tables. So 4.68 + 0.74 + 2.54 - 1.29 = 6.7 us are left for the order of the steps on ScalarE and on TensorE.

  This remainder is worked out, and no kernel with only one of the two orders undone was run; the rows let it be split as an estimate. The second denominator was there only at 352.88 (351.87 + 1.01), about 1 us ahead of its logarithm, since on TensorE it stood behind the first one, which waited 3.00 us for VectorE, and behind gate_up(55) and down(53). With ScalarE's order and one table alone the second exponential would have ended at 352.88 + 0.67 + 0.63 = 354.2 instead of 357.5: 3.3 of the 5.11 us. The other 1.8 need the denominators sooner, so they belong to TensorE's order. And the wait for the numerators is 3.17 us against 1.47 in e7, because TensorE, after an idle time of 1.97, made them mostly at 0.50 of its clock: 1.7 us. That is 6.8 together, near the 6.7 of the balance. So the prediction's phrase is half refuted: handing the sums over is 0.7 us cheaper in e7's order and at full clock, but in the kernel before it did cost, by its place in TensorE's stream and by the clock.
- **Term 5 was right in its size, 2.8 at an equal clock for 2.6.** The comparison of before and changed shows 4.06 us from the addition to SiLU 61, but the rest is the clock, below. One step failed, "down(57) waits for VectorE as before": its wait fell from 2.74 to 0.88, as the remainder that it needs stands behind the counts on VectorE. The prediction looked at the first waiter behind the counts and not at the next.
- **The clock** was put into term 4's bounds. It came, but as a matter of moments. TensorE's windows of the changed kernel and of e1 for the same stretch of the program, in which their streams and waits are the same:

```profile
365.00:367.00 2.00, 2.00 (x8) 0.50 1.12 390
367.00:369.00 2.00, 2.00 (x7) 0.59 0.64 224
369.00:371.00 2.00, 2.00 (x10) 1.00 0.00 0
```
```profile
371.00:373.00 2.00, 2.00 (x6) 0.50 0.26 91
373.00:375.00 2.00, 2.00 (x7) 0.57 0.00 0
375.00:377.00 2.00, 2.00 (x10) 1.00 0.00 0
```

  Counted from the addition (351.76 and 355.07) the full clock is back after 16.9 us in the one and 19.7 in the other, and add to SiLU 61 differs by 1.3 us with no edit there. In the kernel before and in e5 it is back after 19.8, as in e1. The kernel before takes 46.94 us from the addition to SiLU 61, e1 44.16 and e5 44.19: these 2.8 us are the counts. The other 1.3 of the changed kernel's 4.06 are such a moment and belong to no part of the change.

## What to carry to other kernels

When a chain passes over three engines, look for the operation that waits though its input is there: in this kernel the places of the steps in ScalarE's and TensorE's streams were worth about 5 us (the estimate of 6.8 less the clock's 1.7), and the engine of the sums, which the change was about, less than one, with the other sign. Ask of each result not only when it is wanted but what stands ahead of it on its own engine. Slack has to be counted per input and per queue: a late side input stops everything that stands behind its consumer. And where runs scatter by more than an edit is worth, measure an edit by the interval between two instructions around its place, leave the other intervals as the control, and look at the granted clock in it before you call the difference the edit's.

## What was not expected of the hardware

- A wait of TensorE had no fixed price. Waits of 2.84 and 2.85 us at the same place were followed by a clock of 1.00 in one execution and of 0.64 and 0.50 in the next 4 us in another, and that unit took 8.12 and 9.65 us. Waits of 2.74 us ahead of down(57) were followed by 1.00 before the change and by 0.55 and 0.59 in e4.
- With DMA full (shares of 0.96 to 1.05 from 108 to 120 us in e6 and e12, 327 to 408 GB/s) executions that issue the same transfers differ by up to 1.6 us over three units (12.83 in e6, 14.43 in e12); elsewhere such intervals repeat to 0.03.
- A logarithm followed by an exponential that needs it cost 0.67 us from start to start, against 0.53 between the two independent ones of a pair in e5 (1.16 for both): dependence costs ScalarE little more than the overlap.
